# Expert stage of a two-layer kernel: centring of Wq and Wk and b2 moved behind the y stores of the second product, and the token-order tables made by matmuls

### Which function is being tuned?

```python
x = layernorm(x + state_space_scan(x))               # layer 0, first half
# layer 0, second half: 8 experts, D=1024, H=4096, the two best of each token
logits = x @ gate_w.T + gate_b
probs = softmax(logits); vals, idx = top_k(probs, 2)
dense_gate = zeros(N, 8).at[arange(N)[:, None], idx].set(vals)
h = relu(einsum('nd,edh->neh', x, w1) + b1)
y = einsum('neh,eho->neo', h, w2) + b2
x = layernorm(x + einsum('ne,neo->no', dense_gate, y))
# layer 1: causal attention, q and k normalised over each head of 64 (so Wq, Wk can be centred)
x = layernorm(x + attention(x, Wq, Wk, Wv, Wu))
x = layernorm(x + sigmoid(xr @ W_r) * (relu(xk @ W_k)**2 @ W_v))
```

### Which lines change?

The transposing load now is followed on SyncE's queue only by the stores of y. The pieces of Wq and Wk are loaded after the stores of tiles 0 to 3 and centred after the additions of tiles 1 to 4; b2 of the next expert is loaded after the last tile. The trip through DRAM is gone: at the end of the routing four products on VectorE spread positions and gates over masked columns, and four small f32 matmuls bring them into token order. The constants come in with one small load, `cp`.

```diff
+    t_cp = DMA("sync", "lcp", cp, cp_d)
+    pmask, peye = cp[:, 0:8], cp[:, 8:24]
 ...
         def ends():
 ...
+            for v, src in enumerate((posF[:, :, 0], posF[:, :, 1], gate[:, :, 0], gate[:, :, 1])):
+                t = DV("tensor_tensor", perm[:, v].rearrange("p (h i r) -> p h i r", h=2, r=4),
+                       pmask.rearrange("p (h r) -> p h r", h=2).unsqueeze(2).broadcast_to([128, 2, NTILE, 4]),
+                       src.unsqueeze(1).unsqueeze(3).broadcast_to([128, 2, NTILE, 4]), ALU.mult, w=(t, t_cp))
+            for v in range(4):
+                t1 = MM(ps[:, 7, 192 + 16 * v:208 + 16 * v], perm[:, v], peye, start=True, stop=True, w=(t,),
+                        inc=(v == 3))
+            r = ps[:, 7, 192:256].rearrange("p (v i) -> p i v", v=4)
+            t = DV("tensor_scalar", ge[2][:, :, 0:2], r[:, :, 0:2], 0.25, None, ALU.add, w=(t1,))
+            t = DV("tensor_copy", posN, ge[2][:, :, 0:2], w=(t,))
+            S["posn"] = DV("tensor_copy", gateN, r[:, :, 2:4], w=(t,))
 ...
-    to_table = [(d.rearrange("(i p) c -> p i c", p=128), o) for d, o in ((po_d, posU), (ga_d, gate))]
-    of_table = [(o[64 * h:64 * h + 64], d.rearrange("(s i h) c -> h s i c", i=NTILE, h=2)[h]) for h in range(2)
-                for d, o in ((po_d, posN), (ga_d, gateN))]
 ...
         for ev, j in mlp(e, e * CAP, CAP // 128, xgT[e % 2], tk["xg", e], tk, t_w1, t_w2):
-            if ev == "m2" and e == 0 and j == 0:
-                for o, i in to_table:
-                    DMA("sync", "tab", o, i, w=(t_gate,))
-                t_tab = V("tab")
-            if ev == "m1" and e == 1 and j == 8:
-                for o, i in of_table:
-                    t_pos = DMA("sync", "tab", o, i, w=(t_tab,))
-            if ev == "m1" and j % 8 == 0:
-                center_load(4 * e + j // 8)
-            if ev == "m1" and j % 8 == 4:
-                center_run(4 * e + j // 8)
-            if ev == "m1" and j == 1 and e > 0:
-                load_b2(e, w=(tk["yv", e - 1],))
+            if ev == "y":
+                if j > 0:
+                    center_run(4 * e + j - 1)
+                if j < 4:
+                    center_load(4 * e + j)
+                elif e + 1 < NE:
+                    load_b2(e + 1, w=(tk["yv", e],))
             if ev == "m1" and j % 2 == 1 and e + 1 < NE:
                 load_w1(e + 1, j // 2, w=(tk["m1", e, j],))
```

More of the change, by code:

```diff
@@ L48, in build @@
     cg_d = din("cg", [128, 80])
+    cp_d = din("cp", [128, 24])
     cb_d = din("cb", [128, 640], BF16)
@@ L66, in build @@
     ao_d = scratch("aos", [8, 128, T], BF16)
-    po_d = scratch("pos", [T, 2], U32)
-    ga_d = scratch("gas", [T, 2], F32)
     bl_d = scratch("bls", [2, D], BF16)
@@ L131, in build @@
     xgE = [place(f"xgE{i}", [8, 512], F32, (OB + 2048, OF + 26624)[i]) for i in range(2)]
+    cp = place("cp", [128, 24], F32, OB + 7488)
+    posF = place("posF", [128, NTILE, 2], F32, OB + 7584)
+    perm = place("perm", [128, 4, 128], F32, OF + 4096)
     sz = place("sz", [128, NTILE], F32, OB + 7424)
@@ L601, in route @@
                 t = DV("tensor_tensor", a, c, o, ALU.mult, w=(t,))
-                t = DV("tensor_reduce", (v1, v2)[k], a, AX.X, ALU.add, w=(t,))
-                t = DV("tensor_copy", posU[:, ts, k], (v1, v2)[k], w=(t,))
+                t = DV("tensor_reduce", posF[:, ts, k], a, AX.X, ALU.add, w=(t,))
+                t = DV("tensor_copy", posU[:, ts, k], posF[:, ts, k], w=(t,))
             S["rt"] = S["pos"] = t
@@ L740, in build @@
     t_vscan, t_pscan, t_gscan, t_ascan = V("v"), V("p"), V("g"), V("a")
-    t_gate, t_fl = st["gate"], st["fl"]
+    t_gate, t_fl, t_pos = st["gate"], st["fl"], st["posn"]
     tk = {("a", 0): t_vscan, ("a", 2): t_ascan, ("y", 4): t_gate}
@@ L797, in build @@
     tk["ys", 0] = t_zf
-    to_table = [(d.rearrange("(i p) c -> p i c", p=128), o) for d, o in ((po_d, posU), (ga_d, gate))]
-    of_table = [(o[64 * h:64 * h + 64], d.rearrange("(s i h) c -> h s i c", i=NTILE, h=2)[h]) for h in range(2)
-                for d, o in ((po_d, posN), (ga_d, gateN))]
     with only_if(flag[0:1, 0:1], t_fl, "x"):
         X = chain()
-        for o, i in to_table + of_table:
-            X("sync", "dma_start", out=o, in_=i)
         rest = xg_d[MAIN:ROWS, :].rearrange("(a p r) d -> a p (r d)", p=128, r=2)
@@ L1489, in _prep @@
     d["cf"] = cf
+    q = np.arange(128)[:, None]
+    j = np.arange(16)[None]
+    d["cp"] = C(np.concatenate([(q % 2 == j[:, :8] // 4) & (q // 32 == j[:, :8] % 4), q % 32 // 2 == j], 1), np.float32)
     d["cg"] = C(np.concatenate([A("L0_ffn_gate_w").reshape(8, 8, 128).transpose(2, 1, 0).reshape(128, 64),
```

### What did one profiled run look like?

One profiled execution on the slowest core, in us unless ns is written; L12 is line 12 of the kernel. 1 busy time (PEld: TensorE's weight loads), 2 busy tenths in 40 slices (PEclk: granted clock), 3 DMA queues, 4 the chain that ended last, 5 costly groups with the idle time before them and its releaser, 6 DMA issues.

```text
span 2656.8 us, 25477 instructions; the slowest of 8 cores (2628.6 to 2656.8 us)
## 1 busy us (share of the span) xinstructions
PE 1989.0 (75%) x10425; PEld 999.1 (38%) x10537; DVE 692.7 (26%) x1350; ACT 808.8 (30%) x1159; POOL 439.7 (17%) x484
## 2 busy tenths in 40 slices
PE   5653939919969599696996992778788778566766
PEld 2112615605527255272562741333233223232332
DVE  4541010010010100101001102663344344355454
ACT  2222201201203012030120300456678778333222
POOL 1124101001011010010100002210123232112133
PEclk9666969959979799797997996999989999788988
DMA  9677976977939769397693826750001411611100
GB/s 273 226 184 178 167 138 85 128 132 125 164 93 169 139 117 170 89 168 146 116 168 89 155 64 195 212 164 9 2 17 25 86 27 25 131 36 56 40 32 40
DMA packets 143494, 304.33 MB, mean 115 GB/s; under 512 B 63984, under 2 KB 69873, under 8 KB 141300
## 3 DMA queue, kind: packets, MB, share of 16 engines
q0 software_dynamic: 49296, 169.90, 37.9%
q1 hardware_dynamic: 94052, 132.51, 18.3%
HBM read 367.08 MB, written 69.37 MB: 164 GB/s over the span
## 4 chain that ended last, share of the span: by engine, by line
SPq 28%; PE 26%; issue 12%; DVE 12%; ACT 11%; DMA 7%; POOL 4%; DVEq 0%; POOLq 0%; ACTq 0%; another core or an unknown queue 0%
SPq L1431 28%; PE ps L1431 26%; ACT PT L1431 5%; DMA wqf<-WqT 3%; ACT rsd L1431 2%; DVE PT L1431 2%; DMA wqf<-WkT 2%; POOL x3f L1431 1%; DVE lstf L1431 1%; DVE wsum L1431 1%; DMA sumC<-stg 1%; ACT sq L1431 1%; DVE xk L1431 1%; DVE rf L1431 1%; DVE xt L1431 1%
## 5 line engine op out<-in xcount | busy, mean ns | idle before, releaser
L1431 PE MATMUL ps<-W,hT 128*128 128x512 bf16 x2504 | 566.1, 387 | 233.9 <-DVE yst L1431 231.0
L1431 PE MATMUL ps<-xgT,W 128*128 128x320 bf16 x4096 | 559.9, 300 | 30.6 <-DMA xgT<-xgs 30.1
L1431 ACT ACTIVATE hT<-ps,cf 128x640 bf16<-128x640 f32 x256 | 203.0, 793 | 1081.9 <-PE ps L1431 1081.9
L1431 PEld LDWEIGHTS ps<-xgT,W 128*128 128x128 bf16 x4096 | 401.4, 98 | 188.7 <-issue 30.2
L1431 PEld LDWEIGHTS ps<-W,hT 128*128 128x128 bf16 x2560 | 253.6, 99 | 545.1 <-DVE yst L1431 234.4
L1431 POOL DMA_DIRECT2D W<-w x256 | 135.6, 537 | 1103.4 <-PE ps L1431 1049.1
L1431 ACT ACTIVATE PT<-ps 128x1024 bf16<-128x1024 f32 (+7 forms) x384 | 272.0, 793 | 82.2 <-PE ps L1431 79.3
L1431 DVE TENSOR_REDUCE wsum<-wqf 128x8 f32<-128x512 f32 x32 | 21.9, 686 | 921.6 <-DMA wqf<-WqT 535.1
L1431 PE MATMUL ps<-PT,Vg 128*128 128x512 bf16 (+3 forms) x628 | 191.9, 365 | 58.1 <-DVE PT L1431 56.6
L1431 PE MATMUL ps<-qz,KT 128*128 128x512 bf16 (+3 forms) x627 | 186.9, 364 | 19.1 <-POOL qz L1431 12.4
L1431 DVE TENSOR_TENSOR PT<-PT,cb 128x128 bf16<-128x128 bf16 x256 | 111.6, 456 | 177.3 <-ACT PT L1431 174.4
(11 more groups left out here) (208 smaller groups left out, 1578.6 us busy)
## 6 DMA issues: line engine op xcount, KB each, us to landing
W<-w POOLq DMA_DIRECT2D x256, 512.0 KB, 39.3
ybs<-yst SPq DMA_DIRECT2D x40, 512.0 KB, 2.8
xgs<-zero SPq DMA_DIRECT2D x20, 512.0 KB, 17.1
xTf<-xT SPq DMA_DIRECT2D x8, 1024.0 KB, 18.1
xt<-x SPq DMA_DIRECT2D x16, 512.0 KB, 8.7
x1s<-xt SPq DMA_DIRECT2D x16, 512.0 KB, 5.0
x1c<-x1s SPq DMA_DIRECT2D x32, 256.0 KB, 7.7
x2s<-x1c SPq DMA_DIRECT2D x16, 512.0 KB, 2.9
```

The source lines that it names most:

```text
L1431: ins = getattr(eng, method)(*args, **kw)
```

### How long did it take before?

| what | value |
|---|---|
| median of 3 runs | 2644.66 us (2635.55 to 2655.49) |
| the profiled execution | 2658.42 us, span 2656.8 us |
| spans of the cores | 2628.6 to 2656.8 us |
| busy PE, ACT, DVE, POOL | 75%, 30%, 26%, 17% |
| chain that ended last | SPq 28%, PE 26%, issue 12%, DVE 12%, ACT 11%, DMA 7% |
| idle of PE before a matmul of the second product | 233.9 us, of it 231.0 us until DVE `yst` |
| idle of PE before a matmul of the first product | 30.6 us, of it 30.1 us until DMA `xgT` |
| landing of a y store, median | 2.8 us |

### What was expected?

TensorE was taken as the expert stage's limit except where it waits for SyncE's in-order queue. Savings of 231.0 + 7 x 3.0 = 252 us less 7 given back took 2644.7 to about 2400 us, range 2380 to 2435.

### Faster or slower?

Faster: a run takes 8.5% less time than it did.

| | before | with the change |
|---|---|---|
| median | 2642.99 us | 2420.59 us |
| ratio, 95% interval | | 0.9153 [0.9117, 0.9188] |
| profiled execution | 2658.42 us | 2420.41 us |
| mean of the 8 cores: start of the first expert | 242.6 us | 242.4 us |
| mean: the eight experts, first to last matmul | 1352.0 us | 1113.5 us |

The kernel is 222.4 us faster by the medians and 238.0 us by the two profiled executions. The means of stages are worked out from the timelines of TensorE of the eight cores, the last one with the cores' spans.

What follows compares the result with a forecast made beforehand.

Steps and rivals of the forecast that it cites:

- All of TensorE's wait for the additions goes, 231.0 us: Expert stage, second product: TensorE's idle time before VectorE's additions, 231.0 us over all experts by the page, all taken away.
- A slow restart of 3.0 us after each wait goes too: Second product after the idle time: 192 matmuls take 44.39 us against 41.4; 3.0 us saved for each of seven experts.
- b2 and the centring both stand in the way: SyncE's queue: b2 and four load-centre-store turns of Wq or Wk behind the transposing load delay the additions, 24.63 us idle.
- The table trips' cost is inside the 231.0 us: Table trips that put expert 1's transposing load off to 500 us go too; their wait is counted inside the 231.0.
- The transposing load has slack and the small load at the start costs 1 us: Transposing load starts 2 us later but has slack; the small load at the kernel's start gives back 1 us.
- It would be slower if the load stretched to 175 us: Slower case: packed traffic stretches the transposing load, seven turns of 180 us, 35 us more, about 2680 us; slower had 0.01.
- Expert 0 gives back 2 us: Expert 0: the first store competes with weight loads, 2 us given back.
- After the last expert, 1.6 us for centring and 2.8 us for storing the last piece of Wk, about 4 us: After the last expert: last piece centred and stored before Wq is read, x1 loads behind; 1.6 + 2.8, so 4 us.
- 2644.7 - 245: Whole kernel: net saving 252 - 7 = 245 us taken off 2644.7 us, giving about 2400 us.

### Why the prediction came out as it did

The main cause of the 222 us is the order of work behind the transposing load. In the kernel before that load holds SyncE's queue for 92 to 99 us from near the start of the first product, in experts 0 and 2 to 6, and about 97 us behind that start TensorE has filled both pairs of banks with two tiles of the second product and can't go on before the first addition. Between the load and that addition stood b2 and four turns of load, centre and store, as these rows of expert 5 in the kernel before show:

```profile
1133.82 96.10 SPq L1431 DMA_TRANSPOSE xgT<-xgs  x1
...
1235.12 0.69 DVE L1431 TENSOR_REDUCE wsum<-wqf 128x8 f32<-128x512 f32 x1 [101.79 <-DMA wqf<-WkT]
...
1250.93 0.69 DVE L1431 TENSOR_REDUCE wsum<-wqf 128x8 f32<-128x512 f32 x1 [3.60 <-DMA wqf<-WkT]
...
1252.53 2.35 DVE L1431 TENSOR_TENSOR yst<-ps,b2r 128x1024 f32<-128x1024 f32 x2
```

So TensorE waited 21 to 27 us in each of experts 2 to 6 and 44 to 48 us in expert 0. In expert 1, where the table trip kept the queue until 489 to 513 us and the load then held it for 50 to 70 us, it waited 54 to 59 us. Moving b2 and the centring with the tables left alone took 200.6 us off the expert stage in the profiled executions, and 182.5 us off the median (2646.6 to 2464.1 us, ratio 0.9295); making the tables by matmuls with the order left alone took off 37.7 us of the stage (ratio 0.9836). Together it is 238.5 us of the stage in the profiles, and no gain or loss from combining them is seen.

The forecast was 2400 us with 2380 to 2435 as range; the median is 2420.6 us, inside the range and 20.6 us above the forecast. Point by point:

- *All of TensorE's wait for the additions goes, 231.0 us.* Right in kind: 223.9 us in the mean of the cores became 1.1 us. 231.0 is the wait of the one core that the page shows; the others had 217.5 to 229.9 us.
- *A slow restart of 3.0 us after each wait goes too.* Right in kind, too large: of the 238.5 us that the stage lost, 222.8 are waiting, so 15.7 / 7 = 2.2 us are left for each of seven experts. The 3.0 us came from one row of 44.39 us, the longest of that core's seven (43.36 to 44.39 us).
- *b2 and the centring both stand in the way.* Right, and not equal. With b2 moved alone the kernel took 2685.3 us against 2657.1 to 2671.9, no gain; with the centring moved alone 2514.8 and 2525.2 us; both 2464.1 us.
- *The table trips' cost is inside the 231.0 us.* Right: with the tables by matmuls in the old order the waits fell by 37.3 us in the mean and the stage by 37.7 us. The forecast had not sized it. With the order changed and the trip kept I had expected 12 to 20 us of wait in expert 1, and this was wrong; it was 30.5 to 41.6 us. The trip held the queue 101 us instead of 76, and b2, issued behind it, ended the wait only 25 us after its issue.
- *The transposing load has slack and the small load at the start costs 1 us.* The slack was there, though the load starts 4 to 8 us behind the first product and in expert 1 some 23 us, not 2 us later: experts 1 to 6 all take 138.6 us. The cost at the start is not seen (242.6 and 242.4 us).
- *It would be slower if the load stretched to 175 us.* It did not: the seven loads beside the experts took 81 to 99 us in the changed kernel. By the forecast's own numbers that case is 7 x 180 - (7 x 138.7 + 252) = 37 us slower, not 35.
- *Expert 0 gives back 2 us.* Its wait was 0.0 to 3.1 us; that the first store's competition with weight loads makes it was not tried.
- *After the last expert, 1.6 us for centring and 2.8 us for storing the last piece of Wk, about 4 us.* This term was too small. The queue reached the load of WqS, the centred Wq, 12.7 instead of 1.9 us behind the last matmul, the first combine started 7.2 us later, and the rest of the program is 6.2 us longer in the mean. With the last centring moved back to the first product of the last expert, the kernel took 2418.6 against 2425.0 us. The sum lacked a stall of VectorE: a multiplication of 8 values for each partition, 0.17 us in the median of its 32 places, took 5.05 us beside GpSimd's memset. And the load of WqS was issued 5.8 us behind the store of the last piece (1366.04 and 1371.80 us), not 2.8.

What made 2400 into 2420.6 is above all none of these but the start of the subtraction, and this is the step that failed: "2644.7 - 245". The 245 us were read from an execution of 2658.42 us and taken off the median of other ones. From profile to profile the saving is 238.0 us, from median to median 222.4, and the 15.6 us between them are mostly the distance of that execution from the kernel's median (15.4 us). Subtracted from its own execution the sum gives 2413 us, 7 us from the 2420.41 us measured, and by the means of the cores these are about the restarts' 7 x 0.8 and the hand-over's 2 us. Why that execution was a long one is not shown, since only one was profiled. It is tempting to say that its waits were the long ones. In the runs of the result the kernel before took 2635.6 to 2655.5 us and the changed one only 2420.4 to 2420.7, which fits. But in a second set of runs the kernel before took 2642.9 to 2646.6 us in five executions (2679.2 us in a sixth) and the changed one 2423.1 to 2430.0 us, so there the spread did not go with the wait. The saving was the same in both sets: 222.4 us, and 2646.6 - 2425.0 = 221.6 us.

### What carries over to other kernels?

Where a queue issues in order, look for its one long entry and ask of everything behind it who waits for it and when: loads and small computations that feed the next step go ahead of it, stores that nobody waits for may stand behind. A computation that waits for such a queue also holds up all that its engine has behind it, so moving only the data (b2) or only the computation shows little or a part. Take a wait off the execution it was read from: here 245 us from an execution 15 us above the median made most of the error.

### What did the runs show of the hardware?

The time for which a transposing load of 1.3 MB holds SyncE's queue differs with what else runs. In the changed kernel it is 7.10 us for the first one, at 237 us, with no weight load issued from 153 to 247 us, and 81.25 us and 92.25 to 96.24 us for the others, beside the weight loads. With only b2 and the centring moved it is 19.78 us for the one that began at 509.93 us, 50 us behind the last issue of a weight load. The Trainium skill, DMA: Bandwidth & Descriptors, section "Issuing engines are not separate DMA queues", says that DMAs of all issuing engines run on the same 16 DMA engines and interleave, and that the issue itself is usually small beside the DMA; the trace fits the first (in the kernel before, the DMA share is 1.01 to 1.09 in each 10 us of the load from 1300 to 1396 us, with weight loads issued beside it), while this load's issue holds the queue for 92 us and more of the 101.4 us (median) to its landing. That the weight loads' traffic is the cause was not tried by itself: around the 19.78 us load the DMA share was 1.02 to 1.08 as well.

The table trip is another such case: its two stores move 16 KB each, yet in the kernel before they landed 55.1 and 114.9 us behind their issue, and with only b2 and the centring moved the second and the y store behind it held the queue 101 us. The trip is made of runs of 8 bytes, and the profile's page counts 63984 packets under 512 B before and 55840 after. The Trainium skill, DMA: Bandwidth & Descriptors, section "Why small descriptors are slow (HBM only)", tells of a fixed cost for each packet; that fits, but the cost of one was not measured here, and no run tried the trip with longer runs.

VectorE's small multiplication stood still until GpSimd's memset was over (1365.11 and 1365.08 us), on all 8 cores. The row of all 32 such multiplications, with min, median and max in ns:

```profile
L1434 DVE TENSOR_SCALAR wsum<-wsum x32: 171/172/5053, 371.6 to 1360.1; 128x8 f32<-128x8 f32 x32
```

The Trainium skill, SBUF — State Buffer, section "Who interferes with whom", says that `tensor_scalar` can run in a two-port mode and that it and a GpSimd instruction then exclude each other for the whole instruction, while `tensor_reduce` doesn't contend; both fit the trace, where the reduction just before took its usual 0.68 us beside the same memset.

After a wait TensorE restarts at half clock. Windows of the kernel with only the tables changed (us; busy time and count of PE, PEld, DVE, ACT, POOL; granted clock; DMA share; GB/s), around the restart at 558.8 us:

```profile
543.00:553.00 10.00, 0.00 (x0) 0.00 (x0) 3.10 (x6) 0.00 (x0) 0.00 (x0) 0.50 0.29 77
553.00:563.00 10.00, 4.17 (x13) 1.63 (x14) 3.81 (x5) 0.00 (x0) 0.00 (x0) 0.56 0.44 158
563.00:573.00 10.00, 10.00 (x48) 4.51 (x46) 0.00 (x0) 0.00 (x0) 0.00 (x0) 1.00 0.01 2
```

The clock is 0.50 (1.2 GHz) in the idle stretch, 0.56 in the one with the restart and 1.00 (2.4 GHz) in the next. In the changed kernel it stays at 1.00 through the last expert (1219 to 1358 us), and a removed wait was worth its length and some 2.2 us more.
